# Two feed-forward stages with unpadded tiles and accumulation in SBUF, and an attention whose values go pair by pair

## The diff under test

Items still come sorted by expert, but without padding: expert groups follow each other through 16 and 8 full tiles. A piece is the part of a tile that belongs to one expert; there are at most 23 and 15 of them. Each piece is gathered (rows that are not its own come from a row of the table that no token owns), goes through gate, up and down projection, and is added with its weights into its tile of an accumulator in SBUF, whose tile number VectorE reads into a register. The 0/1 matrix and the sum are done per full tile, seven steps later than before. The copy of the turned tile moves from VectorE to ScalarE, the gather waits for an earlier event, four experts' weights instead of five are split ahead of the second table of the routing and four instead of three behind it, and the wait for all weights is at the first gate instead of ahead of the loop. The accumulator lies over the normed and transposed x, and ScalarE zeroes it. In the attention, the products with the values are issued after each pair, with half as many buffers for the exponentials.

```diff
-    CODES = S + S % 2
+    FULL = TOP * T
+    PIECES = S + S % 2
+    LAST_OF = E - 1
+    LATE = 2 * PIECES + FULL
...
-    W_PARTS = (0, 3, 4, 5, E)
-
-    XT_LEAD, HID_LAG, DOWN_LAG, SUM_LAG = 2, 1, 2, 3
+    W_PARTS = (0, 3, 4, E)
+
+    XT_LEAD, HID_LAG, DOWN_LAG = 2, 1, 2
+    SPREAD_LAG, DONE_LAG, SUM_LAG = 1 + LAST_OF, DOWN_LAG + LAST_OF, 3 + LAST_OF
-    STEPS = range(-XT_LEAD, S + SUM_LAG)
+    STEPS = range(-XT_LEAD, FULL + SUM_LAG)
...
-        xnt = s.sb("xnt", [P, T * P])
+        xnt = c.both[:, TILES:TILES + T, :].rearrange("p t d -> p (t d)")
+        y_acc = c.both[:, 0:FULL, :]
...
-            for j in range(S):
-                if j + AHEAD < S:
-                    if j:
-                        pool.wait_ge(high_done, j)
-                    gather(j + AHEAD)
+            for j in range(S - AHEAD):
+                if j:
+                    pool.wait_ge(silu_done, j)
...
+            act.wait_ge(x_stored, 32)
+            act.wait_ge(xnt_ready, 2)
+            act.wait_ge(scores_ready, 2)
+            for lo in range(0, FULL, TILES):
+                tiles = y_acc[:, lo:lo + TILES].rearrange("p t d -> p (t d)")
+                nc.scalar.activation(tiles, c.ident[:, 0:1].broadcast_to([P, TILES * D]), ACT.Copy, scale=0.0).then_inc(acc_done, 1)
...
                     act.wait_ge(both_ready, j + 1)
                     nc.scalar.activation(hid[j % HID_RING][:, 0:HID], p_gate[j % 2][:, 0:HID], ACT.Silu).then_inc(silu_done, 1)
-                x = j + XT_LEAD
-                if x < S:
+                hidden, x = turns(j)
+                if hidden or x:
+                    act.wait_ge(turn_ready, turned_at(j))
+                    at = slice(0 if hidden else HID_PAD, HID_PAD + P if x else HID_PAD)
+                    nc.scalar.activation(turned[j % 3][:, at], p_turn[:, at], ACT.Copy).then_inc(turn_copied, 1)
+                if x:
                     act.wait_ge(turn_copied, turned_at(j))
-                    nc.scalar.activation(x_parts[x % 3][:, 0, :], turned[j % 3][:, HID_PAD:], ACT.Copy).then_inc(x_high, 1)
-                done = j - DOWN_LAG
-                if 0 <= done < S:
-                    if done == 0:
-                        act.wait_ge(weight_at_ready, 1)
-                    act.wait_ge(y_ready, done + 1)
+                    nc.scalar.activation(x_parts[(j + XT_LEAD) % 3][:, 0, :], turned[j % 3][:, HID_PAD:], ACT.Copy).then_inc(x_high, 1)
+                done = j - DONE_LAG
+                if 0 <= done < FULL:
+                    act.wait_ge(acc_done, ZEROED + done + LAST_OF + 1)
                     if done >= SUM_RING:
                         act.wait_ge(summed, done - SUM_RING + 1)
-                    nc.scalar.activation(y_parts[done % SUM_RING][:, 0, :], p_y, ACT.Copy,
...
-            then(nc.vector.tensor_scalar(padded_count[:, 1:], rank[:, T, :], (P - 1) / 2.0, ROUND, ALU.add, ALU.add))
-            then(nc.vector.tensor_tensor_scan(bases[:], padded_count[:], minus_round[:], 0.0, ALU.add, ALU.add))
+            then(nc.vector.tensor_tensor_scan(bases[:, 1:E], rank[:, T, 0:E - 1], no_counts[:], 0.0, ALU.add, ALU.add))
...
+            then(nc.vector.scalar_tensor_tensor(out=piece_code[:], in0=best_atf[:], scalar=float(P), in1=code[:], op0=ALU.mult, op1=ALU.add))
+            row_codes = rows.rearrange("p t k -> p (t k)").unsqueeze(2)
+            then(nc.vector.tensor_tensor(in_piece[:], c.pack_r["slot_code"][:, 0:PIECES].unsqueeze(1).broadcast_to([P, ITEMS, PIECES]),
+                                         piece_code[:].rearrange("p t k -> p (t k)").unsqueeze(2).broadcast_to([P, ITEMS, PIECES]),
+                                         ALU.is_equal))
+            own.did(nc.vector.tensor_tensor(piece_value[:], in_piece[:], row_codes.broadcast_to([P, ITEMS, PIECES]), ALU.mult))
...
+            then(nc.vector.tensor_tensor(in_tile[:], c.pack_r["slot_code"][:, 0:FULL].unsqueeze(1).broadcast_to([P, ITEMS, FULL]),
+                                         items.unsqueeze(2).broadcast_to([P, ITEMS, FULL]), ALU.is_equal))
+            nc.vector.tensor_tensor(late_values[:, :, 2 * PIECES:], in_tile[:], row_codes.broadcast_to([P, ITEMS, FULL]), ALU.mult).then_inc(weights_ready, 1)
+
+            dve.wait_ge(table_ready, 1)
+            nc.vector.tensor_copy(x_index[:], p_table[:, 0:PIECES]).then_inc(index_ready, 1)
+            then(nc.vector.tensor_scalar(starts[:], bases[0:1, 1:E], -(P - 1) / 2.0, ROUND, ALU.add, ALU.add))
+            then(nc.vector.scalar_tensor_tensor(out=first_piece[:], in0=starts[:], scalar=ROUND + P * (FULL - 1), in1=c.pack_r["slot_at"][0:1, 1:E],
+                                                op0=ALU.min, op1=ALU.add))
+            then(nc.vector.tensor_tensor(begun[:], first_piece[:].unsqueeze(1).broadcast_to([1, S, E - 1]),
+                                         c.pack_r["slot_code"][0:1, 0:S].unsqueeze(2).broadcast_to([1, S, E - 1]), ALU.is_le))
+            then(nc.vector.tensor_reduce(whose[:, 0, :], begun[:], axis=AX_X, op=ALU.add))
+            then(nc.vector.scalar_tensor_tensor(out=whose[:, 1, :], in0=c.pack_r["slot_at"][0:1, 0:S], scalar=1.0 / P, in1=whose[:, 0, :],
+                                                op0=ALU.mult, op1=ALU.subtract))
+            nc.vector.tensor_copy(piece[:], whose[:]).then_inc(piece_ready, 1)
+            dve.wait_ge(weight_table_ready, 1)
+            own.did(nc.vector.tensor_copy(token_at[:], p_weight[:, 2 * PIECES:LATE]))
+            then(nc.vector.tensor_copy(weight_at[:], p_weight[:, 0:PIECES]))
+            nc.vector.tensor_tensor(weight_at[:], weight_at[:], p_weight[:, PIECES:2 * PIECES], ALU.add).then_inc(weight_at_ready, 1)
+            dve.wait_ge(weight_at_ready, 1)
             if first:
                 split_weights(2)
 
-            dve.wait_ge(table_ready, 1)
-            nc.vector.tensor_copy(x_index[:], p_table[:, 0:CODES]).then_inc(index_ready, 1)
-            then(nc.vector.tensor_tensor(ended[:], bases[0:1, 1:E].unsqueeze(1).broadcast_to([1, S, E - 1]),
...
-                nxt = j - 1
-                if 0 <= nxt < S:
+                nxt = j - SPREAD_LAG
+                if 0 <= nxt < FULL:
                     if nxt >= SUM_RING:
                         dve.wait_ge(summed, nxt - SUM_RING + 1)
                     nc.vector.tensor_scalar(spread[nxt % SUM_RING][:], token_codes[:], token_at[:, nxt:nxt + 1], None,
                                             ALU.is_equal).then_inc(spread_done, 1)
-                hidden, x = turns(j)
-                if hidden or x:
-                    dve.wait_ge(turn_ready, turned_at(j))
-                    at = slice(0 if hidden else HID_PAD, HID_PAD + P if x else HID_PAD)
-                    nc.vector.tensor_copy(turned[j % 3][:, at], p_turn[:, at]).then_inc(turn_copied, 1)
+                if 0 <= j - DOWN_LAG < S:
+                    tile = dve.value_load(piece[0:1, 1, j - DOWN_LAG:j - DOWN_LAG + 1], min_val=0, max_val=FULL - 1)
                 if 0 <= j < S:
                     dve.wait_ge(silu_done, j + 1)
                     h = hid[j % HID_RING][:, 0:HID]
                     nc.vector.tensor_tensor(h, h, p_up[j % 2][:, 0:HID], ALU.mult).then_inc(mult_done, 1)
-                if x:
+                if turns(j)[1]:
                     nxt = j + XT_LEAD
                     dve.wait_ge(x_high, nxt + 1)
                     parts = x_parts[nxt % 3]
                     nc.vector.tensor_tensor(parts[:, 1, :], turned[j % 3][:, HID_PAD:], parts[:, 0, :].bitcast(F32), ALU.subtract).then_inc(x_low, 1)
                 done = j - DOWN_LAG
                 if 0 <= done < S:
+                    here = y_acc[:, bass.ds(tile, 1), :].rearrange("p a d -> p (a d)")
+                    dve.wait_ge(acc_done, ZEROED + done)
+                    dve.wait_ge(y_ready, done + 1)
+                    nc.vector.scalar_tensor_tensor(out=here, in0=p_y, scalar=weight_at[:, done:done + 1], in1=here,
+                                                   op0=ALU.mult, op1=ALU.add).then_inc(acc_done, 1)
+                done = j - DONE_LAG
+                if 0 <= done < FULL:
                     dve.wait_ge(high_done, done + 1)
                     parts = y_parts[done % SUM_RING]
-                    nc.vector.scalar_tensor_tensor(out=parts[:, 1, :], in0=p_y, scalar=weight_at[:, done:done + 1],
-                                                   in1=parts[:, 0, :].bitcast(F32), op0=ALU.mult, op1=ALU.subtract).then_inc(low_done, 1)
-
...
-            pe.wait_ge(expert_ready, 1)
-            if first:
-                pe.wait_ge(w_low, E)
+            keep_warm(nc, bank[7][:], c.pack_first.all[:, 0:CHUNK], WARM_GATHER)
+
+            pe.wait_ge(piece_ready, 1)
+            def load_expert(j):
+                experts[j] = pe.value_load(piece[0:1, 0, j:j + 1], min_val=0, max_val=E - 1)
+
             experts = {}
             for j in STEPS:
                 if 0 <= j < S:
```

(132 more changed lines are left out.)

11 lines of the change are left out of this document (2 added, 9 removed).

## What the kernel has to compute

```
x = x + attention_a(norm(x))         # no softmax, 8 heads
x = x + experts(norm(x))
x = x + attention_b(norm(x))         # softmax, 16 heads of width 8
x = x + experts(norm(x))

def experts(xt):                     # xt: tokens x 128
    scores = xt @ Wg.T
    best, index = top_k(scores, 2)
    y_e = (silu(xt @ W1[e].T) * (xt @ W2[e].T)) @ W3[e].T
    return sum over the two chosen e of best * y_e
```

## The kernel as it stood

| what | value |
|---|---|
| median of 3 runs | 335.61 us (334.23 to 347.13) |
| the profiled execution: its time, the slowest core's span | 335.07 us, 333.3 us |
| spans of the 8 cores | 326.7 to 333.3 us |
| busy over the span: PE, DVE, ACT, POOL | 298.6, 231.9, 162.3, 55.8 us |
| L743, copy of the turned tile, DVE | x44, 619 ns mean |
| L737, the 0/1 matrix, DVE | x38, 644 ns mean |
| L633 and L757 in one step, weighted result, ACT and DVE | 0.35 and 0.35 us |
| L657, weight split of one expert, DVE | 0.83 to 0.88 us |
| stretch 142 to 270 us (softmax attention): PE, DVE, ACT busy | 118.6, 93.2, 85.0 us |

### Its profile

The page is one execution under the profiler, slowest core; times in us unless marked ns, Lnnn a source line. Parts: engine busy times, 40 slices in busy tenths (PEclk is TensorE's granted clock), DMA queues, the critical chain, the costliest instruction groups (busy, mean ns, idle before and its releaser), DMA issues. The chain is left out here.

```text
span 333.3 us, 5799 instructions; the slowest of 8 cores (326.7 to 333.3 us)
## 1 busy us (share of the span) xinstructions
PE 298.6 (90%) x1956; PEld 227.6 (68%) x1956; DVE 231.9 (70%) x603; ACT 162.3 (49%) x337; POOL 55.8 (17%) x73
## 2 busy tenths in 40 slices
PE   7689897999999993977989999999999977899994
PEld 3565385999999982544667667677676544799893
DVE  3548966977877757397977787888970255588772
ACT  2137952433333324577566768567668530334331
POOL 0400035233323001017001103000000002533200
PEclk9789555999999997698999999999999987699999
DMA  7981001010101000003000200200000000211700
GB/s 178 319 304 63 2 14 41 19 25 18 26 24 23 3 2 0 0 1 67 0 2 0 65 0 2 61 5 0 2 2 0 2 32 9 46 24 22 22 2 31
DMA packets 4125, 12.15 MB, mean 36 GB/s; under 512 B 1057, under 2 KB 1698, under 8 KB 3842
## 3 DMA queue, kind: packets, MB, share of 16 engines
q1 hardware_dynamic: 2882, 9.30, 9.6%
q0 software_dynamic: 1216, 2.49, 5.4%
HBM read 9.16 MB, written 1.05 MB: 31 GB/s over the span
## 5 line engine op out<-in xcount | busy, mean ns | idle before, releaser
L1169 DVE TENSOR_REDUCE s_row_max<-s_bank 128x1 f32<-128x512 f32 x128 | 80.2, 682 | 18.1 <-PE s_bank L1298 18.0
L1108 ACT ACTIVATE s_prob<-s_bank 128x512 f32<-128x512 f32 x128 | 68.3, 619 | 33.3 <-PE s_bank L1326 32.4
L1298 PE MATMUL s_bank<-k_pad,s_q_st 128*128 128x512 f32 x128 | 54.4, 438 | 3.6 <-DVE s_row_max L1169 2.9
L1326 PE MATMUL s_bank<-s_q_st,k_pad 128*128 128x256 f32 x256 | 55.1, 303 | 0.7 <-ACT s_whole L1095 0.6
L1326 PEld LDWEIGHTS s_bank<-s_q_st,k_pad 128*128 128x128 f32 x256 | 44.8, 193 | 13.3 <-issue 6.2
L593 POOL DMA_INDIRECT f_x_slot<-x_rows,f_x_index x38 | 36.7, 965 | 97.8 <-ACT f_y_parts L633 51.7
L743 DVE COPY f_turned<-f_bank 128x512 f32<-128x512 f32 (+2 forms) x44 | 27.2, 619 | 27.2 <-PE f_bank L832 25.1
L818 PE MATMUL f_bank<-w_high,f_x_parts 128*128 x152 | 39.5, 344 | 1.1 <-DVE f_x_parts L752 0.5
L851 PE MATMUL f_bank<-f_spread,f_y_parts 128*128 128x512 f32 (+1 forms) x152 | 37.8, 370 | 0.5 <-DVE f_y_parts L757 0.5
L621 ACT ACTIVATE hid<-f_bank 128x352 f32<-128x352 f32 x38 | 17.6, 464 | 40.9 <-PE f_bank L818 40.9
L625 ACT ACTIVATE f_x_parts<-f_turned 128x128 fp32r<-128x128 f32 x38 | 11.8, 311 | 43.4 <-DVE f_turned L743 43.3
(11 more groups left out here) (158 smaller groups left out, 377.6 us busy)
## 6 DMA issues: line engine op xcount, KB each, us to landing
w_in<-in_w_in SPq DMA_DIRECT2D x2, 1408.0 KB, 13.4
w_out<-in_w_out SPq DMA_DIRECT2D x2, 768.0 KB
k_pad<-s_k_st SPq DMA_DIRECT2D x12, 128.0 KB, 2.4
pack_b<-in_pack_b SPq DMA_DIRECT2D x1, 777.0 KB
f_x_slot<-x_rows,f_x_index POOLq DMA_INDIRECT x38, 2.7
x<-in_x SPq DMA_DIRECT2D x2, 256.0 KB, 4.5
x_rows<-xn SPq DMA_DIRECT2D x2, 256.0 KB, 3.2
pack_first<-in_pack_first SPq DMA_DIRECT2D x1, 320.0 KB, 4.2
```

The costliest lines, as they stand in the source:

```text
L1108: nc.scalar.activation(prob[n % (PROB_PAIRS * GH)][:].rearrange("p a q -> p (a q)"), e_bank(n)[:], ACT.Exp, scale=SCALE).then_inc(exp_done, 1)
L1169: nc.vector.reduce_max(row_max[u % 2][:, t, h, half:half + 1], p_s[n % RING][:], AX_X).then_inc(max_done, 1)
L1298: nc.tensor.matmul(p_s[n % RING][:], q_st[g][:, at + t * P:at + (t + 1) * P], k_pad[g % 2][h][:, half * HALF:(half + 1) * HALF], start=Tru ...
L1326: last = nc.tensor.matmul(e_bank(n)[:, a * UQ:(a + 1) * UQ], k_pad[g % 2][h][:, first:first + P], q_st[g][:, at:at + UQ], start=True, stop ...
```

## Timing with the edit

The edit saved 3.3% of the run time.

The changed kernel takes 0.967 of the time before (95% interval 0.960 to 0.974), about 324 us in place of 335.7. The median of its four runs is 331.58 us because in the two others (338.58 and 342.52 us) cores of one die ran slower at a lower granted clock; the ratio rests on the undisturbed runs, 323.67 and 324.58 us.

What follows compares the result with a forecast made beforehand. TensorE was taken to bound both feed-forward loops: 335.6 - 10.4 (sums dropped) + 0.5 (little slack) + 2 (finer attention runs) = 327.7 us, with 323.5 to 333.5 expected eight times in ten.

Steps and rivals of the forecast that it cites:

- The main cause: seven steps of each loop lose the sum, and TensorE bounds the loops: Both feed-forward loops: seven steps each lose the sum on TensorE, 7.1 us in the first and 3.3 in the second, 10.4 saved.
- slack that the shorter steps might lack: Feed-forward steps without the sum, about 2.0 us: the chain from silu to accumulation has little slack, 0.5 us taken off.
- VectorE's relief brings nothing: Feed-forward loops: VectorE gives away the turned copy and drops seven spreads per loop; no gain counted, as TensorE bounds them.
- Register load and accumulation fit in: Feed-forward loops: VectorE's new register loads and accumulations fit into the time its dropped work frees; no cost counted.
- the strongest way to the other side: Register load and accumulation stall VectorE, 0.3 us in each of 38 steps; with finer runs at 4 us, 341 us.
- The attention's finer runs cost 2 us: Softmax attention: 32 runs of values in place of 16; sixteen more entries and exits cost about 2 us.
- The price of a run: Softmax attention: entering and leaving a run of value matmuls costs TensorE some 0.1 to 0.15 us, an estimate.
- TensorE is nearly full: Softmax attention: TensorE is busy for 118.6 of 128 us, the reason given for counting the extra runs at about 2 us.
- The routing changes by about 0: Routing: operations of some tenths each come and go; one more split falls behind the tables, x transposes stop waiting: about 0.

## Review

### Why the prediction was right, and where it was not

The forecast was 327.7 us, between 323.5 and 333.5; about 324 was measured, near the lower end. Direction and main cause held; one step had the wrong sign, and one was missed. The two partly cancel, which is luck.

**The main cause: seven steps of each loop lose the sum, and TensorE bounds the loops.** Shown. The prediction took 7 x 1.01 + 7 x 0.47 = 10.4 us for it, less 0.5 for slack that the shorter steps might lack. The stretches from first to last gate fell by 6.1 and 4.1 us, and with seven matmul groups of the sum's size put back into each loop 9.0 us returned there (332.98 us, ratio 0.995, against 0.967 for the whole change). In the first loop the term was too large: a step goes from 2.99 to 2.08 or 2.10 us, 0.9 less and not 1.01, because the first two matmuls of a gate take 0.41 us behind the down projection and 0.32 behind the sum, and one of the seven steps takes 2.42 us for a reason not looked for. In the second it was exact, 2.54 to 2.07 us, 7 x 0.47 = 3.3 in all; the other 0.8 of the 4.1 us is mostly a wait of the kernel before that the sum of the forecast didn't hold. On seven of its eight cores the last steps are longer than the rest, by 0.9 us in the mean of the cores (on cores 3 and 7 one step of 3.64 us in place of 2.55), and on five of them the trace shows TensorE wait there for a late gather, 0.4 to 0.6 us. In the changed kernel the gathers are issued earlier and no such step is left. That the two loops together gave 10.2 us, so near to 10.4, is partly luck: 1.0 too much in one and 0.8 too little in the other.

**VectorE's relief brings nothing.** Right. With the turned copy alone moved to ScalarE, VectorE's busy time fell from 231.9 to 211.8 us, and the kernel took 334.85 us, ratio 0.999 (0.997 to 1.002).

**Register load and accumulation fit in.** Right: full steps of the changed kernel take 3.00 to 3.02 and 2.55 us, against 2.99 and 2.54 before. The danger named as the strongest way to the other side, 0.3 us in each of 38 steps, did not show.

**The attention's finer runs cost 2 us.** This step failed: the attention's stretch fell, from 136.6 to 133.9 us. The price of a run was right: two runs of 16 matmuls hold TensorE for 2.00 us and one of 32 for 1.86, so sixteen more runs cost 16 x 0.14 = 2.2 us. The Trainium skill says in "TensorEngine Tiling (Array Packing)", Key Properties, that a change of the tiling mode drains TensorE. These runs are 128x32 tiles among 128x128 ones, so the 0.14 us agrees with it, but no run here separates the drain from the rest. What the sum left out is what a long run does to the other engines. While TensorE does 32 matmuls with the values, it makes no new scores; ScalarE uses up those that are there and is idle for 2.3 us, and afterwards TensorE waits for VectorE, mostly for the row maximum. "TensorE is nearly full" (118.6 of 128 us) hid this idle time: in 80 us from the middle, at a granted clock of 1.00, it was 2.2 to 3.2 us on the eight cores before and 0.2 to 0.3 after. With this part alone in the kernel before, the stretch took 133.7 us and the kernel 0.995 (0.993 to 0.998) of the time; with runs of two pairs put back into the changed kernel the stretch took 135.7. The clock has a small part in this: between cores with the same granted clock in the attention's first 18 us the difference is 2.4 us (at 0.82: 137.6 against 135.2), and the other 0.3 of the 2.7 goes with a mean of 0.86 there in place of 0.85. Length of the run and number of buffers were changed together; with runs of two pairs, three buffers and four gave the same time.

**The routing changes by about 0.** Right in the first feed-forward (23.7 to 23.6 us), missed in the second (15.2 to 17.1). There the gathers land late: on core 3 TensorE waited 3.8 us for the second one, where the longest such wait had been 1.8. The rows of a gather that are not the piece's own all come from row 0 of the table. There are as many as before, but more of them now stand in the first gathers of the loop: on core 3 the first seven ask for row 0 434 times in place of 302, and on the eight cores together 3183 times in place of 2189 (worked out from the routing of the inputs). A core's own count doesn't decide alone, since on core 0 it is 379 in both kernels and its seventh gather still landed after 6.1 us in place of 3.6. With these rows fetched from 128 different ones the gathers landed after 2.5 us at the median in place of 6.7, and the stretch took 15.6 us. The time of the whole kernel did not confirm the gain (ratio 0.968, 0.965 to 0.971, against 0.967, 0.960 to 0.974): on four cores a pause of ScalarE, whose cause stays open, made the loop behind it longer by as much.

The two misses, -4.7 us in the attention (2 forecast, -2.7 measured) and +1.8 in the routing, and terms of a few tenths leave the measured time about 3 us under the forecast.

### What to carry to other kernels

Ask of a step which engine's instructions follow each other without a gap: only work taken from that engine shortens the loop (10.4 us forecast for 28 matmuls per loop; 9.0 came back when they were put back), and 20 us taken from its neighbour bring nothing. Where two engines feed each other through a short ring of buffers, count a long block by the pauses that it leaves behind it as well as by its own time: sixteen more entries cost 2.2 us here, and the attention still became 2.4 us shorter at the same clock. Let filler rows of a gather come from different addresses: the gathers then landed after 2.5 us in place of 6.7.

### What the runs showed of the hardware that was not expected

Many gather descriptors for one 512-byte row of HBM are served slowly. With the same bytes and the same number of packets (1216 on the gathers' queue, 2.49 MB), a packet of the second loop's gathers took 0.41 to 0.71 us in the mean (by core) when all filler rows were row 0, and 0.12 to 0.13 us when they were spread over 128 rows. The gathers landed after 6.7 us at the median (2.6 to 9.5) in the one case and after 2.5 (2.4 to 3.6) in the other, and on core 3 the 16 DMA engines were up to 90% and up to 10% busy in a slice of the span. In the first loop, where the first seven gathers of core 3 ask 256 times for row 0 and not 434, the landing was 2.8 us at the median. The kernel before shows it too: the last three gathers of its second loop on core 7 belong to slots that no expert uses, ask for row 0 alone, and landed after 5.1, 6.5 and 5.9 us, where its first seven had taken 2.5 to 3.5. Whether the row's place in HBM, a DMA engine or something between them is what serves slowly, no run separates. The Trainium skill gives, in "DMA: Bandwidth & Descriptors", Latency and other measured facts, an HBM access of 0.2 us on average and 2 us at high load. The spread here has another reason than load: the packets took three to six times as long while only 34 to 40 GB/s were moved, so it came from where the reads went and not from how much they moved.
